# Feed-forward layer: routing weights spread through DRAM and multiplied in ahead of the down product, sums kept in PSUM

### Which function is being tuned?

```python
gate = xf @ Wg + bg                                   # 8 logits per token
probs = softmax(top_k-masked gate); w = probs[:, :6] * routed_mask
g = einsum('td,ndh->tnh', xf, Wgate) + bgate          # 6 routed experts, 128 wide
u = einsum('td,ndh->tnh', xf, Wup) + bup
h = silu(g) * u
eo = einsum('tnh,nhd->tnd', h, Wdown) + bdown
routed_out = einsum('tnd,tn->td', eo, w)
share = silu(xf @ Ws_up + bs_up) @ Ws_down + bs_down  # 2 shared experts
return routed_out + share                             # then x + gb * this
```

### What was edited?

Three things are rearranged in the feed-forward layer. The routing weights are transposed, stored to DRAM as rows and read back spread over all 128 partitions; GpSimd multiplies them into the activated gate (`weigh`), between the up and the down product. With that, all down products, the shared one and the biases of a batch add up in one PSUM area `f`, and the sums on VectorE go away; VectorE multiplies `f` by the block's gate once per batch and takes over the split of the shared units. The routing of batch b+1 is computed in batch b, with `ht` double-buffered, and the last two down products of a batch come in the next one. Logits and biases are taken in split passes in place of float32 matmuls. The loops over batches are unrolled. The host lays the biases out as a stack of high and low copies, with `bg` padded.

```diff
...
-
-            return psum[:, Y_BANK[k]:Y_BANK[k] + 2, :].rearrange("p k (t n) -> p (k t) n", t=2)
+        f = psum[:, F_BANK:F_BANK + 2, :].rearrange("p k (t n) -> p (k t) n", t=2)
...
+            def spread_weights(b):
+                sp.wait_ge(w_rows_ready, b * 2 + 2)
+                sp.dma_start(w_dram[b], w_rows[W_RAW:W_RAW + NE, :]).then_inc(w_stored, DMA_INC)
+                if b >= 2:
+                    sp.wait_ge(weighted, (b - 1) * NE)
+                sp.wait_ge(w_stored, b * DMA_INC + DMA_INC)
+                for k in range(2):
+                    at = slice(k * NE // 2, (k + 1) * NE // 2)
+                    sp.dma_start(wb[b % 2][:, at, :], w_dram[b:b + 1, at, :].to_broadcast([P, NE // 2, SEQ]))\
+                      .then_inc(wb_loaded[k], DMA_INC)
+
+            spread_weights(0)
...
-            def finish(b):
-
-                pool.wait_ge(summed, b * DOWN + DOWN + 1)
-                alone(pool, y_free, b * DMA_INC + DMA_INC)
-                gate = gates[:, bass.ds(b, 1), D:2 * D].to_broadcast([P, NT, D])
-                pool.tensor_tensor(y[:], f[:], gate, ALU.mult).then_inc(f_read, 1)
+                pool.wait_ge(ht_hi, b)
+                pool.tensor_tensor(ht[b % 2][1][:], ht32[:], ht[b % 2][0][:], ALU.subtract).then_inc(ht_split, 1)
+
+            def weigh(b, n):
+                pool.wait_ge(wb_loaded[2 * n // NE], b * DMA_INC + DMA_INC)
+                pool.wait_ge(silu_done, b * HID + NS + n + 1)
+                pool.tensor_tensor(gated[:, n % LAG, :], gated[:, n % LAG, :], wb[b % 2][:, n, :], ALU.mult)\
+                    .then_inc(weighted, 1)
+
+            def add_residual(b):
+                pool.wait_ge(f_read, b + 1)
                 pool.wait_ge(xres_loaded, b * DMA_INC + DMA_INC)
-                alone(pool, f_read, b + 2)
                 pool.tensor_tensor(y[:], y[:], xres[:], ALU.add).then_inc(y_ready, 1)
...
+            layer_norm_rstd(1)
+            for b in range(B):
+                if b + 1 < B:
+                    ht_split_lo(b + 1)
+                for n in range(NE):
+                    weigh(b, n)
+                    if n == 0 and b >= 1:
+                        add_residual(b - 1)
+                    if n == 3 and b + 2 < B:
+                        layer_norm_rstd(b + 2)
...
+            def route_exp(b):
+                act.wait_ge(shifted_ready, b + 1)
+                act.activation(weight[:], shifted[:], ACT.Exp).then_inc(weight_exp, 1)
+
+            def route_rows(b):
+                act.wait_ge(w_rows_psum, b + 1)
+                if b >= 1:
+                    act.wait_ge(down_psum, (b - 1) * DOWN + 1)
+                    act.wait_ge(w_stored, b * DMA_INC)
+                act.activation(w_rows[:], psum[0:W_COLS, MISC[0], :], ACT.Copy).then_inc(w_rows_ready, 1)
+                act.activation(w_stack[:], psum[0:STACK, MISC[0], :], ACT.Copy).then_inc(w_rows_ready, 1)
...
+            def silu(b, n):
+                act.wait_ge(up_psum, b * UP + NS + 2 * n + 1)
+                if b * NE + n >= LAG:
+                    act.wait_ge(glu_done, b * NE + n - LAG + 1)
+                act.activation(gated[:, n % LAG, :], psum[:, G_BANK + n % 2, :], ACT.Silu,
+                               bias=b_gate[:, n:n + 1]).then_inc(silu_done, 1)
+
+            def hi(b, n):
+                act.wait_ge(glu_done, b * NE + n + 1)
+                if b * NE + n >= LAG:
+                    at = b * NE + n - LAG
+                    act.wait_ge(down_psum, at // NE * DOWN + at % NE + 2)
+                act.activation(hid[n % LAG][0][:], hid32[:, n % 2, :], ACT.Copy).then_inc(hid_hi, 1)
+
+            for b in range(B):
                 for m in range(NS):
-                    act.wait_ge(up_psum, b * UP + m + 1)
-                    act.activation(shid32[:, m, :], psum[:, m, :], ACT.Silu,
-                                   bias=b_sup[:, m:m + 1]).then_inc(silu_done, 1)
-                    act.wait_ge(silu_done, b * HID + m + 1)
-                    hi(b, m, shid[m], shid32[:, m, :])
+                    shared(b, m)
+                if b == 0:
+                    route_exp(0)
+                    silu(0, 0)
+                    silu(0, 1)
+                    route_rows(0)
+                if b + 1 < B:
+                    ht_evacuate(b + 1)
                 for n in range(NE):
-                    act.wait_ge(up_psum, b * UP + NS + 2 * n + 1)
-                    act.activation(gated[:, n % 2, :], psum[:, n % 2, :], ACT.Silu,
-                                   bias=b_gate[:, n:n + 1]).then_inc(silu_done, 1)
-                    if n == 0:
-                        act.wait_ge(shifted_ready, b + 1)
-                        act.activation(weight[:], shifted[:], ACT.Exp).then_inc(weight_exp, 1)
-                    act.wait_ge(glu_done, b * NE + n + 1)
-                    hi(b, NS + n, hid[n % 2], hid32[:, n % 2, :])
-                    if n == 1:
-                        act.wait_ge(weight_t_psum, b + 1)
-                        act.activation(weight_t[:], psum[0:NE + 1, WEIGHT_T_BANK, :], ACT.Copy).then_inc(weight_t_ready, 1)
-                    if n == NE - 2 and not last:
-                        ht_evacuate(b)
-                if not last:
-
-                    act.wait_ge(up_psum, b * UP + UP)
-                    ht_split_hi(b)
-
-            with act.Fori(0, B - 1) as b:
-                batch(b)
-            batch(B - 1, last=True)
+                    if b or n >= 2:
+                        silu(b, n)
+                    if n == (2 if b else 3) and b + 1 < B:
+                        route_exp(b + 1)
+                    hi(b, n)
+                    if n == (3 if b else 5) and b + 1 < B:
+                        route_rows(b + 1)
...
+                raw = w_cols[:, :, W_RAW:W_RAW + NE]
+                dve.tensor_tensor(raw, kept[:, :, 0:NE],
                                   inv_total[:].rearrange("p (t i) -> p t i", i=1).to_broadcast([P, NT, NE]),
                                   ALU.mult).then_inc(weight_ready, 1)
+                dve.wait_ge(weight_ready, b * 3 + 2)
+                dve.tensor_copy(w_round[:], raw).then_inc(weight_ready, 1)
+                dve.wait_ge(weight_ready, b * 3 + 3)
+                dve.tensor_copy(w_cols[:, :, W_HI:W_HI + NE], w_round[:]).then_inc(w_cols_ready, 1)
+                dve.tensor_copy(w_cols[:, :, W_HI2:W_HI2 + NE], w_round[:]).then_inc(w_cols_ready, 1)
+                dve.tensor_tensor(w_cols[:, :, W_LO:W_LO + NE], raw, w_round[:], ALU.subtract).then_inc(w_cols_ready, 1)
...
             def glu(b, n):
                 dve.wait_ge(up_psum, b * UP + NS + 2 * n + 2)
-                dve.wait_ge(silu_done, b * HID + NS + n + 1)
-                dve.scalar_tensor_tensor(out=hid32[:, n % 2, :], in0=psum[:, 2 + n % 2, :], scalar=b_up[:, n:n + 1],
-                                         in1=gated[:, n % 2, :], op0=ALU.add, op1=ALU.mult).then_inc(glu_done, 1)
-
-            def add_expert(b, n):
-
-                if n == 0:
-                    dve.wait_ge(f_read, b + 1)
-                    dve.wait_ge(weight_ready, b * 2 + 2)
-                dve.wait_ge(down_psum, b * DOWN + (n + 1 if n < NE - 1 else DOWN))
-                src = y_bank(n % 2 if n < NE - 2 else 1)
-                for t in range(NT):
-                    w = weight1[:, t, n:n + 1]
-                    if n == 0:
-                        last = dve.tensor_scalar(f[:, t, :], src[:, t, :], w, None, ALU.mult)
-                    else:
-                        last = dve.scalar_tensor_tensor(out=f[:, t, :], in0=src[:, t, :], scalar=w, in1=f[:, t, :],
-                                                        op0=ALU.mult, op1=ALU.add)
-                last.then_inc(summed, 1)
-
-            def add_shared(b):
-                dve.wait_ge(down_psum, b * DOWN + DOWN - 1)
+                dve.wait_ge(weighted, b * NE + n + 1)
+                dve.scalar_tensor_tensor(out=hid32[:, n % 2, :], in0=psum[:, U_BANK + n % 2, :], scalar=b_up[:, n:n + 1],
+                                         in1=gated[:, n % LAG, :], op0=ALU.add, op1=ALU.mult).then_inc(glu_done, 1)
+
+            def lo(b, n):
+                dve.wait_ge(hid_hi, b * HID + NS + n + 1)
+                dve.tensor_tensor(hid[n % LAG][1][:], hid32[:, n % 2, :], hid[n % LAG][0][:], ALU.subtract)\
+                   .then_inc(hid_split, 1)
...
+            def gate_output(b):
+                dve.wait_ge(down_psum, b * DOWN + DOWN)
+                if b >= 1:
+                    dve.wait_ge(y_free, b * DMA_INC)
                 for k in range(2):
-                    last = dve.tensor_tensor(f[:, 2 * k:2 * k + 2, :], y_bank(0)[:, 2 * k:2 * k + 2, :],
...
+                    at = slice(k * NT // 2, (k + 1) * NT // 2)
+                    gate = gates[:, b:b + 1, D:2 * D].to_broadcast([P, NT // 2, D])
+                    last = dve.tensor_tensor(y[:, at, :], f[:, at, :], gate, ALU.mult)
+                last.then_inc(f_read, 1)
...
+            for b in range(B):
```

(201 more changed lines are left out.)

229 lines of the change are left out of this document (115 added, 114 removed).

### What does the profiler show before the change?

The page is one execution under the profiler, slowest core; times in us unless marked ns, Lnnn a source line. Parts: engine busy times, 40 slices in busy tenths (PEclk is TensorE's granted clock), DMA queues, the critical chain, the costliest instruction groups (busy, mean ns, idle before and its releaser), DMA issues. The chain is left out here.

```text
span 1780.9 us, 34423 instructions
## 1 busy us (share of the span) xinstructions
PE 1705.5 (96%) x10744; PEld 1528.4 (86%) x10744; DVE 1213.9 (68%) x2992; ACT 952.5 (53%) x2177; POOL 561.8 (32%) x729
## 2 busy tenths in 40 slices
PE   6899999999999999999999999999999979999997
PEld 5899889989998999899989998999899957777776
DVE  5666766676667666766676667666766677777676
ACT  5555555556555555555555555555555554444333
POOL 3332432242233233333233233233333222222221
PEclk9899999999999999999999999999999999999999
DMA  7100010000000000100010001000000011111101
GB/s 266 54 0 0 2 34 0 0 23 12 0 0 27 8 0 0 35 0 0 0 35 0 0 0 35 0 0 0 25 0 0 0 60 36 35 47 35 35 24 36
DMA packets 28685, 38.50 MB, mean 22 GB/s; under 512 B 1783, under 2 KB 26366, under 8 KB 28414
## 3 DMA queue, kind: packets, MB, share of 16 engines
q1 hardware_dynamic: 28670, 38.31, 6.6%
HBM read 29.92 MB, written 8.39 MB: 22 GB/s over the span
## 5 line engine op out<-in xcount | busy, mean ns | idle before, releaser
L302 POOL TENSOR_SCALAR probs<-probs,inv_sum 128x256 f32<-128x256 f32 (+2 forms) x384 | 179.0, 483 | 705.9 <-DVE inv_sum L533 705.9
L380 ACT ACTIVATE probs<-probs,neg_max 128x256 f32<-128x256 f32 (+3 forms) x512 | 283.1, 554 | 154.4 <-DVE neg_max L526 154.4
L559 DVE TENSOR_TENSOR pt_lo<-psum,pt_hi 128x512 fp32r<-128x512 f32 (+1 forms) x384 | 207.4, 596 | 94.1 <-ACT pt_hi L396 90.0
L396 ACT ACTIVATE pt_hi<-psum 128x512 fp32r<-128x512 f32 (+1 forms) x384 | 174.4, 527 | 137.6 <-PE psum L701 137.6
L526 DVE CUSTOM_DVE_ANT_0 probs<-psum,mask 128x256 f32<-128x256 f32 (+3 forms) x512 | 220.6, 486 | 12.3 <-PE psum L584 12.2
L584 PE MATMUL psum<-ht_hi,ws_hi 128*128 128x512 f32 x512 | 202.4, 395 | 1.9 <-POOL ht_lo L196 1.9
L584 PE MATMUL psum<-ht_lo,ws_hi 128*128 128x512 f32 x512 | 201.6, 394 | 0.0
L584 PE MATMUL psum<-ht_hi,ws_lo 128*128 128x512 f32 x512 | 200.8, 392 | 0.0
L555 DVE TENSOR_TENSOR v_lo<-psum,v_hi 128x512 fp32r<-128x512 f32 x128 | 87.8, 690 | 160.8 <-ACT v_hi L389 160.8
L701 PE MATMUL psum<-ident,probs 128*128 128x128 f32 x1280 | 164.3, 275 | 24.8 <-DVE v_lo L555 24.8
L584 PE MATMUL psum<-kt_hi,qt_hi 128*128 128x256 f32 (+3 forms) x512 | 178.9, 349 | 1.4 <-DVE kt_lo L466 1.4
(11 more groups left out here) (159 smaller groups left out, 4367.0 us busy)
## 6 DMA issues: line engine op xcount, KB each, us to landing
xin<-in_x SPq DMA_DIRECT2D x8, 512.0 KB, 3.5
xres<-in_x SPq DMA_DIRECT2D x8, 512.0 KB, 4.5
x_dram<-y SPq DMA_DIRECT2D x8, 512.0 KB, 3.2
xin<-x_dram SPq DMA_DIRECT2D x8, 512.0 KB, 3.8
xres<-x_dram SPq DMA_DIRECT2D x8, 512.0 KB, 4.2
wqk<-in_wqk SPq DMA_DIRECT2D x1, 3584.0 KB, 18.2
block_out<-y SPq DMA_DIRECT2D x7, 512.0 KB, 3.2
stage<-in_wv SPq DMA_DIRECT2D x4, 512.0 KB, 10.8
```

The source lines that it names most:

```text
L302: pool.tensor_scalar(row, row, inv_sum[:, odd, t:t + 1], 1.0, ALU.mult, ALU.mult).then_inc(p_norm, 1)
L380: act.activation(row, row, ACT.Exp, bias=neg_max[:, odd, t:t + 1], scale=-1.0, accum_out=row_sum[:, odd, t:t + 1]).then_inc(p_exp, 1)
L396: act.activation(pt[0][:, n * 4 * P:n * 4 * P + T_WIDTH[n]], psum[:, T_BANK[odd][n], 0:T_WIDTH[n]], ACT.Copy).then_inc(t_hi, 1)
L559: dve.tensor_tensor(pt[1][:, at], psum[:, T_BANK[odd][n], 0:T_WIDTH[n]], pt[0][:, at], ALU.subtract).then_inc(t_split, 1)
```

### How fast was the old version?

| what | value |
| --- | --- |
| measured, median of 3 | 1782.93 us |
| profiled execution's span | 1780.9 us |
| TensorE busy, whole span | 1705.5 us (96%) |
| feed-forward layer, first instruction to the end of the span | 1442.70 to 1780.9 us |
| from 1442 to 1781 us: TensorE, VectorE, ScalarE, GpSimd busy | 314.20, 250.24, 141.60, 84.66 us |
| from 1470 us: weighted sums on VectorE, first expert (L1080), others (L1082), shared (L1089) | 11.6, 64.5, 10.3 us |
| from 1470 us: bias matmuls (L1168), logit matmuls (L1174), mean of a record | 426, 593 ns |
| from 1470 us: split of the hidden units on VectorE (L1024), one | 689 ns |
| from 1470 us: residual added on GpSimd (L918), one | 2413 ns |
| from 1470 us: wait of TensorE for the routing weights (L1197) | 12.4 us |
| granted TensorE clock from 1442 to 1781 us | 0.96 of full speed |

### What was predicted before the run?

TensorE was taken to bound the layer: six middle batches lose 12 us, the first about 10 more, the last gives back about 5, so 17 us slower. Forecast 1800 us, 8 times in 10 between 1772 and 1826; chance of slower 0.69.

### Did it help?

Run time went up by 1.0%.

The changed kernel takes 1800.72 us, median of four runs (1795.39 to 1804.08), against 1783.07 us for the kernel before in the same comparison. The ratio is 1.0102, with a 95% interval from 1.0082 to 1.0121: slower by about 1%, or 18 us.

The account below looks back on a forecast made before the run.

Parts of the forecast that it names:

- The sums that leave VectorE were not on the path in full: Feed-forward layer: VectorE's sums, 11 us per batch, ran beside TensorE, so removing them saves less than that.
- TensorE's own work: Per batch after the change: 19.3 us up products, 11.5 us down products and biases, some 3 us logits and transposes; 34 us.
- 43 us per middle batch against 41: Each of six middle batches: 34 us of TensorE work plus 9 us of waits, 2 us more than before; 12 us together.
- The wait for the reading of the sum: Batch start: the shared down product waits about 2 us for VectorE's reading of the old sum, behind expert 0's weighing.
- The wait for the logits: Logit transposes stand behind expert 1's split in TensorE's order, its weighing behind the 2.4 us residual; about 3.5 us per batch.
- The wait for the weights: The ranking, slowed beside GpSimd (2.6 us for one operation), delays expert 2 and the weight transposes; about 3 us per batch.
- The first batch loses about 10 us to routing and the way through DRAM: First batch: it must route and send its weights through DRAM before any down product, losing about 10 us more.
- The last batch gives back about 5 us: Last batch: without routing ahead for a next batch, it gives back about 5 us.
- The ring of silu, weighing, gated product and rounding is near TensorE's pace: Between up and down product: the four steps take 3.5 us per expert, near TensorE's 4.2 us.
- The other side: Three waits kept to 4 us together give 38 us batches and about 1770 us; chance of faster 0.25.

### Why was the prediction right, and where its terms were not?

**The main cause.** The change makes this kernel slower because, in VectorE's fixed order, the reading of a finished batch's sum stands behind the whole chain of the next batch's first expert, and TensorE needs that sum's PSUM space for its shared down product. With this reading alone moved ahead of that expert, the kernel took 1769.8 us instead of 1800.7, 31 us less, and was faster than the kernel before the change (ratio 0.9931, interval 0.9915 to 0.9948). So the rebuilt layer has a gain of about 12 us in it, by the rows mostly from lighter bias and logit matmuls, and one place in one engine's order turned it into a loss of 18 us.

**What the 31 us are made of.** TensorE stood 1.8 to 2.3 us in each of the six middle batches for the sum and, in three of them, 1.6 us for the logits behind it, 18.0 us together. After such waits its granted clock fell from 2.4 to 1.2 GHz in five of the six, in three after the wait for the sum alone, and the spacing of 256-column matmuls went from 0.12 to 0.21 us; the clock of the middle batches was 0.91 on average, some 46 us at the lower level. When spare matmuls filled those waits without removing them, the clock stayed at 1.00 and the kernel took 1786.2 us: that gave 14.5 us, and moving the reading, which takes most of the waiting away, another 16.5 us. The kernel's own matmuls gained more than the 14.5 us: over a stretch of six batches they took 234.6 us in the changed kernel and 213.3 us with the spare ones between them, 21.3 us less, but the spare matmuls with the waits that were left took 23.8 us where the waits had taken 17.7 us. The Trainium skill, in "TensorE: Matmul & The Clock Gate", section "HAM oscillation — how this bites in real kernels", says that waits between groups of matmuls let the clock fall again and that each such fall is paid for anew; the spare matmuls, which raised the clock from 0.91 to 1.00, bear that out. The Trainium skill's formula on the same page, section "Terms", lower-clock time times one half, would make the 46 us an estimated 23 us. The measured 21.3 us agree with it.

**"The sums that leave VectorE were not on the path in full."** This was right, and the rows go further. VectorE lost 91 us of busy time, and with the reading early a middle batch took 37.7 us against 246.1 / 6 = 41.0 us before, 3.3 us less. But TensorE's waits make up only 0.5 us of these 3.3: in the six middle batches of the kernel before it waited 10.6 us, all of them for the routing weights, and with the reading early 7.8 us.

```profile
PE psum L1197 <- DVE f_weight L1060: 10.6, 6, 1.8
```

Most of the rest is TensorE's own work. From one start to the next, the bias matmuls of the six batches took 7.9 us instead of 15.0 and those of the logits 5.6 us instead of 10.9, 2.1 us per batch together, since both come in split passes in place of float32. So the sums that left VectorE were worth little by these rows; a run with them alone taken away was not made.

**"43 us per middle batch against 41."** The measured 42.8 against 41.0 us match, but the terms do not. The sum was 34 us of work for TensorE and three waits:

- The wait for the reading of the sum was put at 2 us and was 2.2 us on average. This step was right, and so was its chain: split of the next input, weighing, gated product, rounding, rest, reading.
- The wait for the logits was put at 3.5 us and was 1.6 us in three batches and nothing in three, 0.8 us on average. The chain behind it was right: in batch 2 the logits were ready 6.5 us after the shared down product began. But that product took 4.9 us at full clock (1557.5 to 1562.4 us), not the 3.2 us that its 28 matmuls were summed to, and longer still in the three batches where the clock fell during it.
- The wait for the weights was put at 3 us and was at most 0.3 us. It rested on a ranking operation of 2633 ns in the kernel before; after the change it takes 418 ns. Before, GpSimd ran the gating, the residual and the split of the shared units at that time; after, it stands idle there (from 1561.1 to 1570.9 us in batch 2, with that operation at 1565.7 us). The Trainium skill, in "SBUF — State Buffer", section "Who interferes with whom", says that a VectorE instruction with two SBUF inputs contends with a GpSimd instruction that reads SBUF. The trace agrees: in a run with the first batch rearranged, VectorE's subtraction for an expert's hidden units took 2.42 us beside a GpSimd subtraction of 2.34 us, and 0.69 us elsewhere.
- TensorE's own work was put at 34 us and is about 36: with the early reading a middle batch of 37.1 us at full clock has 1.0 us of wait for the logits and 0.2 us for the weights in it. (Before, put at about 36, it was 39.3 us, with the waits taken off.) The four bias matmuls with 40 partitions were priced at 0.115 us each. At full clock one of them follows the matmul before it after 0.21 us instead of 0.12 us, the next follows after 0.31 us and the one behind that after 0.22 us, so each puts 0.38 us on top of its price.
- The lower clock was not in the sum at all. It made TensorE's own matmuls 21.3 us longer over six batches, 3.6 us per batch.

Measured, the sum is 36 + 2.2 + 0.8 + 0.2 + 3.6 = 42.8 us. Two waits that were priced 5.5 us too long and 5.6 us of clock and work that were left out cancel: that the total came out was luck, though the direction rests on a wait, the one for the sum, that the prediction had right.

**"The first batch loses about 10 us to routing and the way through DRAM."** It lost 11.0 us, but the way through DRAM does not show in it. With the first batch's routing weights left out, on top of a first batch with the layer norm moved back, the kernel took 1765.3 us against 1764.5 with them. What did hold the first batch was in part the next batch's layer norm, which the change puts ahead of the first expert in every engine's order: moved behind the shared down product on TensorE and behind experts 0 and 1 on GpSimd and ScalarE, it gave back 5.2 us by the measured times (1769.8 to 1764.5 us) and 3.6 us by the traces, counted from the layer's first matmul. Moved on TensorE and GpSimd alone, with the reading left late, it gave nothing that shows (1803.4 us against 1800.7), since ScalarE still had it in front. The waits of TensorE behind the layer's first matmul came to 3.3 us before the change, 13.4 us after it, and 7.0 us with the layer norm moved. Of these 7.0 us, 2.4 us are for the rest of the shared units, which VectorE now makes behind the routing of this batch and a split of weights, and 2.2 us for the rest of an expert's units. No run took the first batch's routing itself away, so that half of the prediction's reason stays open.

**"The last batch gives back about 5 us."** It gave back 2.6 us (46.1 to 43.5 us), and had two more down products to do. TensorE's waits did not shrink: the one for the routing weights (1.9 us) went, as said, but one of 1.7 us for the last expert's rest came in. 1.8 of the 2.6 us lie behind TensorE's last matmul (7.4 us to the end before, 5.6 us after), where the last weighted sum on VectorE (1.7 us) is gone.

**"The ring of silu, weighing, gated product and rounding is near TensorE's pace."** It is near, not over: with all of it in place and only the reading moved, a middle batch took 37.7 us.

**The other side.** The prediction named 1770 us if the three waits together came to 4 us per batch. In the changed kernel they came to about 19 us over six batches, 3.2 us per batch, and it was slower all the same: the clock, which that sentence had not priced, fell after them and cost 3.6 us per batch, and TensorE's own work was 2 us more than the 34 us. With the reading moved it came to 1769.8 us.

### What carries over to other kernels?

When a buffer's last reader is moved to another engine's queue, look at what stands ahead of it there: a reader that frees the space of the engine that sets the pace belongs at the first place where its input is ready, not behind the next batch's work. Price a wait of TensorE with the clock that it may take along; a few waits of 2 us, here, cost about as much again at the lower clock. To take a piece of work out of the way of a first batch, move it on every engine that has it ahead of the chain in its order, since one that is left keeps the whole chain.

### What did the runs show of the hardware?

In five of the six middle batches of the changed kernel the granted clock of TensorE fell to its lower level after waits for VectorE, in three of them after one wait of 2.3 us, in two after one of 1.8 or 2.3 us and one of 1.6 us about 5 us later; in the sixth, with 2.3 and 1.6 us, it did not. Matmuls that nobody reads, about 3.5 us of them per batch, kept it up and were worth 14.5 us. A matmul with 40 partitions between matmuls with 128 took 0.50 us of TensorE's time in place of 0.12 us. A VectorE subtraction of two SBUF operands took 2.42 us beside a GpSimd subtraction, 3.5 times its 0.69 us, and ended 0.6 us after it.
